# Output transposes ahead of the last attention products, and the matrix of step 0 in six parts through a ring of four buffers

### What is the reference?

```python
h = relu(layernorm(x))
S = adj + I
Rf = S / rowsum(S);  Rb = S / colsum(S)[:, None]
Xf = Xb = Xa = h;  Z = 0
for s in range(2):
    logits = (Xa @ W1) @ W2 @ (Xa @ W3).T
    A = softmax(logits kept where the sorted cumulated softmax is < 0.9, plus one)
    Xf = Rf @ Xf;  Xb = Rb @ Xb;  Xa = A @ Xa
    Z += Xf @ U1[s] + Xb @ U2[s] + Xa @ U3[s]
out = x + layernorm(h + Z) * gamma + beta
```

### Which lines change?

In step 0 the matrix row of a tile comes in six parts of four or five blocks through four buffers; step 1 keeps four parts and two buffers. The buffers of both steps and the output tiles `fin` (used in step 1 alone) share one stretch of memory. The transposes of tile 0's outputs (in step 1 those of `gr` alone) are issued ahead of the last attention products of tile 1, and the copy of that bank comes ahead of the scaling of `xs`. In step 0 tile 1's transposes follow the keys and queries of tile 0. In step 1 the order is: transposes of `xs` 0, graph products 0, transposes of `gr` 1, attended products 0, transposes of `xs` 1, graph products 1, attended products 1; each tile has its half of the bank `op`, and both are copied out after the last product. The scaling of the partial outputs (`scale_parts`) moves into the attention loop.

```diff
-PARTS = 4
-SLAB = [(i * NT // PARTS, (i + 1) * NT // PARTS - i * NT // PARTS) for i in range(PARTS)]
+PARTS = (6, 4)
+RING = (4, 2)
+PART_BLOCKS = [(NT + n - 1) // n for n in PARTS]
+SLAB = [[(i * NT // n, (i + 1) * NT // n - i * NT // n) for i in range(n)] for n in PARTS]
...
-        slab = [sb(f"slab{i}", [P, PART_BLOCKS, P]) for i in range(2)]
+        shared = sb("shared", [P, RING[1] * PART_BLOCKS[1] * P + TILES * 2 * D])
+        def buffers(step):
+            n = PART_BLOCKS[step] * P
+            return [shared[:, i * n:(i + 1) * n].rearrange("p (b n) -> p b n", n=P) for i in range(RING[step])]
+        slab = [buffers(step) for step in range(2)]
...
+        SLABS_BEFORE = PARTS[0] * NT
+        def slab_number(step, pair, a, p):
+            return (SLABS_BEFORE if step else 0) + PARTS[step] * (TILES * pair + a) + p
+        def slab_buffer(step, a, p):
+            return (PARTS[step] * a + p) % RING[step]
+        def slab_load(step, pair, a, p):
+            return (SLABS_BEFORE // RING[0] if step else 0) + PARTS[step] * TILES // RING[step] * pair + (PARTS[step] * a + p) // RING[step] + 1
...
-                        n = PARTS * per_tile(step, pair, a) + p
-                        wait(sp, slab_used, n - 1)
+                        n = slab_number(step, pair, a, p) - RING[step] + 1
+                        if step and isinstance(pair, int) and pair == 0:
+                            n = max(n, SLABS_BEFORE)
+                        wait(sp, slab_used, n)
...
-                        load_slab(0, 0)
-                        load_slab(0, 1)
+                        for p in range(RING[step]):
+                            load_slab(0, p)
...
+                    def turn(a, k=0):
+                        grs = gr[1 - par][a]
+                        n = entries_before(step, g - 1) + TILES * PASSES + a * BANKS_OUT[step] + k
+                        if k == 0:
+                            pe.wait_ge(gr_ready, per_tile(step, g - 1, a) + 1)
+                        if k or step == 0:
+                            pe.wait_ge(xs_ready, per_tile(step, g - 1, a) + 1)
+                        if step == 0:
+                            s = [grs[:, 0:P], grs[:, P:D], xs[a][:, 0:P], xs[a][:, P:D]]
+                        else:
+                            s = [grs[:, b * P:(b + 1) * P] for b in range(4)] if k == 0 else [xs[a][:, 0:P], xs[a][:, P:D]]
+                        transposes(n, ((a * BANKS_OUT[step] + k) % 2, s))
...
+                                if k == PASSES and a == TILES - 1:
+                                    turn(0)
                                 pe.wait_ge(tr_copied, base + a * PASSES + k)
...
+                        def project_graph(a):
+                            wait(pe, op_copied, per_tile(step, g - 1))
+                            pe.wait_ge(tr_copied, base + 2 * a + 1)
+                            for d in range(2 * DH):
+                                wgt = u12[:, d % DH, D:2 * D] if d < DH else u12[:, d % DH, 0:D]
+                                last = pe.matmul(op[:, a * D:(a + 1) * D], pt[0][:, d * P:(d + 1) * P], wgt, start=d == 0, stop=False)
+                            last.then_inc(pt_used, 1)
+                        def project_attended(a):
+                            pe.wait_ge(tr_copied, base + 2 * a + 2)
+                            for d in range(DH):
+                                last = pe.matmul(op[:, a * D:(a + 1) * D], pt[1][:, d * P:(d + 1) * P], u3s[:, d, :],
+                                                 start=False, stop=d == DH - 1)
+                            last.then_inc(pt_used, 1)
...
                         if step:
-                            for a in range(TILES):
-                                turn(a)
-                                project(a)
+                            turn(0, 1)
+                            project_graph(0)
+                            turn(1, 0)
+                            project_attended(0)
+                            turn(1, 1)
+                            project_graph(1)
+                            project_attended(1)
                         elif begin or solve:
-                            for a in range(TILES):
-                                turn(a)
                             keys_and_queries(0)
+                            turn(1)
                             project(0)
...
-                                if step == 0 and end and a == 0 and p == 1:
+                                if step == 0 and end and a == 0 and p == 2:
                                     remainders(1)
...
+                    def scale_parts():
+                        for a in range(TILES):
+                            act.wait_ge(part_loaded[a], 16 * g)
+                            act.activation(part[a][:, D:2 * D], part[a][:, D:2 * D], ACT.Copy,
+                                           scale=ratio[:, bass.ds(TILES * (g - 1) + a, 1)]).then_inc(part_scaled, 1)
...
-                        act.wait_ge(pt_used, op_done(step, g - 1, a))
+                        act.wait_ge(pt_used, op_done(step, g - 1, 1 if step else a))
...
+                                if step and a == 1 and k == PASSES - 2:
+                                    scale_parts()
+                            if a == 1:
+                                copy_bank(base + TILES * PASSES, 0, BLOCKS)
                             act.wait_ge(pt_used, ax_done(step, g - 1, a))
```

More of the change, by code:

```diff
@@ L40 @@
 GROUPS = NT // TILES
-PARTS = 4
-PART_BLOCKS = (NT + PARTS - 1) // PARTS
-SLAB = [(i * NT // PARTS, (i + 1) * NT // PARTS - i * NT // PARTS) for i in range(PARTS)]
+PARTS = (6, 4)
+RING = (4, 2)
+PART_BLOCKS = [(NT + n - 1) // n for n in PARTS]
+SLAB = [[(i * NT // n, (i + 1) * NT // n - i * NT // n) for i in range(n)] for n in PARTS]
 CHUNK = 512
@@ L116, in gnn_program @@
         part = [sb(f"part{a}", [P, 2 * D]) for a in range(TILES)]
-        fin = [sb(f"fin{a}", [P, 2 * D]) for a in range(TILES)]
+        fin = [shared[:, RING[1] * PART_BLOCKS[1] * P + a * 2 * D:RING[1] * PART_BLOCKS[1] * P + (a + 1) * 2 * D] for a in range(TILES)]
         y = [f[:, 0:D] for f in fin]
@@ L202, in gnn_program @@
         q_loaded = [sem(f"q_loaded{a}") for a in range(TILES)]
-        slab_loaded = [sem(f"slab_loaded{i}") for i in range(2)]
+        slab_loaded = [sem(f"slab_loaded{i}") for i in range(RING[0])]
         slab_used = sem("slab_used")
@@ L360, in load_slab @@
                     def load_slab(a, p, step=step, pair=g + 1):
-                        n = PARTS * per_tile(step, pair, a) + p
-                        wait(sp, slab_used, n - 1)
-                        j, blocks = SLAB[p]
-                        sp.dma_start(slab[p % 2][:, 0:blocks, :],
+                        n = slab_number(step, pair, a, p) - RING[step] + 1
+                        if step and isinstance(pair, int) and pair == 0:
+                            n = max(n, SLABS_BEFORE)
+                        wait(sp, slab_used, n)
+                        j, blocks = SLAB[step][p]
+                        i = slab_buffer(step, a, p)
+                        sp.dma_start(slab[step][i][:, 0:blocks, :],
                                      adjt[bass.ds(TILES * pair + a, 1), :, j:j + blocks].rearrange("t p b n -> p (t b) n")
-                                     ).then_inc(slab_loaded[p % 2], 16)
+                                     ).then_inc(slab_loaded[i], 16)
                     def load_queries(a, step=step, pair=g + 1):
@@ L406, in slot @@
                     if begin:
-                        for p in range(2, PARTS):
+                        for p in range(RING[step], PARTS[step]):
                             load_slab(0, p)
@@ L411, in slot @@
                     if begin:
-                        for p in range(PARTS):
+                        for p in range(PARTS[step]):
                             load_slab(1, p)
@@ L573, in slot @@
                             pe.wait_ge(u_loaded, 96)
[L574 to L585, removed]
@@ L587, in project @@
                         def project(a):
                             wait(pe, op_copied, per_tile(step, g - 1, a))
[L589 to L608, removed]
@@ L610, in slot @@
-                        if step:
-                            for a in range(TILES):
-                                turn(a)
-                                project(a)
+                            i = a % 2
+                            pe.wait_ge(tr_copied, base + a + 1)
+                            for d in range(DH):
+                                pe.matmul(op[:, :], pt[i][:, d * P:(d + 1) * P], u12[:, d, :],
+                                          start=d == 0, stop=False, skip_group_check=True)
@@ new lines, in project @@
+                            for d in range(DH):
+                                last = pe.matmul(op[:, 0:D], pt[i][:, (2 + d) * P:(3 + d) * P], u3s[:, d, :],
+                                                 start=False, stop=d == DH - 1, skip_group_check=True)
```

(30 more changed lines are left out.)

### Where does the old version spend its time?

One profiled execution on the slowest core, in us unless ns is written; L12 is line 12 of the kernel. 1 busy time (PEld: TensorE's weight loads), 2 busy tenths in 40 slices (PEclk: granted clock), 3 DMA queues, 4 the chain that ended last, 5 costly groups with the idle time before them and its releaser, 6 DMA issues.

```text
span 2508.0 us, 31186 instructions
## 1 busy us (share of the span) xinstructions
PE 2097.7 (84%) x8746; PEld 1496.2 (60%) x8746; DVE 1989.3 (79%) x5600; ACT 1257.0 (50%) x1782; POOL 167.1 (7%) x223
## 2 busy tenths in 40 slices
PE   2768995999999999806899999595999999999556
PEld 1456774777777778605356755455566567557245
DVE  1378878887778888884788988888889889888882
ACT  3434554555555565403266565444665665675421
POOL 1010000000000000000000001010110011011011
PEclk9988998999999999957999999897999999999887
DMA  4453444344455544100421121020211211211100
GB/s 119 117 139 67 112 103 111 84 108 107 102 123 128 130 109 110 60 0 9 134 72 34 43 68 54 23 61 16 75 37 48 67 42 42 67 54 39 34 18 21
DMA packets 95035, 180.96 MB, mean 72 GB/s; under 512 B 9440, under 2 KB 54944, under 8 KB 94880
## 3 DMA queue, kind: packets, MB, share of 16 engines
q1 hardware_dynamic: 87392, 135.07, 18.4%
q0 software_dynamic: 7488, 44.31, 9.2%
HBM read 158.89 MB, written 20.45 MB: 72 GB/s over the span
## 4 chain that ended last, share of the span: by engine, by line
PE 63%; DVE 18%; DMA 6%; ACT 5%; issue 4%; DVEq 3%; SPq 0%; POOL 0%; POOLq 0%; ACTq 0%
PE sg L656 25%; PE ax L508 21%; DMA slab<-in_adjt 5%; PE tr L486 5%; DVE found L1225 3%; DVE w L1218 3%; PE lg L526 3%; PE lg L527 3%; DVE e L1374 2%; DVE w L1074 2%; PE op L603 2%; ACT pt L718 2%; PE op L595 1%; DVE e L1387 1%; DVEq L990 1%
## 5 line engine op out<-in xcount | busy, mean ns | idle before, releaser
L656 PE MATMUL sg<-feat,slab 128*128 128x257 f32 (+1 forms) x2704 | 901.7, 490 | 45.6 <-DMA slab<-in_adjt 40.6
L656 PEld LDWEIGHTS sg<-feat,slab 128*128 128x128 f32 x2704 | 510.0, 190 | 420.3 <-issue 327.2
L878 ACT ACTIVATE junk<-e,minus_t 128x3327 fp8e4<-128x3327 f32 x144 | 442.1, 3070 | 173.6 <-DVE minus_t L1067 148.0
L718 ACT ACTIVATE pt<-tr 128x512 f32<-128x512 f32 (+1 forms) x442 | 238.4, 557 | 342.8 <-PE tr L486 342.2
L786 ACT ACTIVATE e<-lg 128x512 f32<-128x512 f32 (+1 forms) x350 | 196.4, 566 | 424.8 <-PE lg L527 424.2
L486 PE MATMUL tr<-ident,e 128*128 128x128 f32 x1352 | 204.7, 278 | 239.5 <-DVEq L1395 131.9
L486 PEld LDWEIGHTS tr<-ident,e 128*128 128x128 f32 x1352 | 170.3, 144 | 283.8 <-DVEq L1395 105.4
L508 PE MATMUL ax<-xa,pt 128*128 128x256 f32 x1352 | 329.0, 386 | 6.2 <-ACT pt L718 6.2
L508 PE MATMUL ax<-feat,pt 128*128 128x256 f32 x1352 | 328.2, 385 | 6.4 <-ACT pt L718 6.4
L1074 DVE SCALAR_TENSOR_TENSOR w<-e,tx 128x3327 f32<-128x3327 f32 x84 | 309.5, 3684 | 7.1 <-issue 0.2
L508 PEld LDWEIGHTS ax<-xa,pt 128*128 128x128 f32 x1352 | 248.2, 193 | 41.3 <-ACT pt L718 7.3
(11 more groups left out here) (263 smaller groups left out, 1907.9 us busy)
## 6 DMA issues: line engine op xcount, KB each, us to landing
slab<-in_adjt SPq DMA_DIRECT2D x104, 448.0 KB, 3.4
xa<-in_adjt POOLq DMA_DIRECT2D x52, 832.0 KB, 8.9
slab<-in_adjt SPq DMA_DIRECT2D x104, 384.0 KB, 3.2
part_dram<-part SPq DMA_DIRECT2D x26, 256.0 KB, 4.1
part<-part_dram SPq DMA_DIRECT2D x26, 256.0 KB, 2.7
xa<-in_x SPq DMA_DIRECT2D x1, 3328.0 KB, 15.2
qh<-q_hi SPq DMA_DIRECT2D x52, 64.0 KB, 2.7
ql<-q_lo SPq DMA_DIRECT2D x52, 64.0 KB, 2.8
```

Of the source, the lines that this page charges most:

```text
L656: last = pe.matmul(dst, slab[p % 2][:, b, :], rhs, start=j == 0, stop=False)
L718: act.activation(pt[i][:, 0:blocks * P], tr[i][:, 0:blocks * P], ACT.Copy).then_inc(tr_copied, 1)
L878: act.activation(junk[:, 0:N], es[a][:, 0:N], fn, bias=minus_t[:, a:a + 1], accum_out=into[:, a:a + 1], saturate=False).then_inc(probed, 1)
```

### What were the times without the change?

| | |
|---|---|
| Time, median of 3 (lowest, highest) | 2510.07 us (2509.63, 2513.19) |
| Profiled execution, its time | 2509.82 us |
| Profiled execution, its span | 2508.0 us |
| Mean granted TensorE clock | 0.944 of full |
| TensorE matmuls busy | 2097.7 us (84%) |
| VectorE busy | 1989.3 us (79%) |
| ScalarE busy | 1257.0 us (50%) |
| GpSimd busy | 167.1 us (7%) |
| Memory traffic | 180.96 MB, 72 GB/s over the span |

### What happened to the run time?

New time over old: 0.9862, so faster.

The changed kernel takes 2475.44 us (median of 4 runs, 2473.16 to 2476.34) where the kernel before took 2510.26 us beside it. The ratio is 0.9862, 95% interval 0.9848 to 0.9876: 34.8 us less. The forecast was 2467 us, 43 us less.

A forecast was written before the change was run, and what follows sets the result against it. TensorE was taken to set the pace wherever no VectorE list runs long, with VectorE capping the gain. 2510 less 27 (step 0) less 16 (step 1) gave about 2467 us, range 2453 to 2485.

The forecast's parts named there:

- The loads of step 0: Matrix pieces in step 0: two loads in flight come slightly late; the ring removes TensorE's wait, 27 us over ten pairs.
- The cap by VectorE: Step 0: VectorE takes over beyond 2.95 us a pair, so 2.7 us counted for each of ten pairs, 27 us.
- the early transposes of step 0: Output transposes issued earlier in step 0: 0.3 us a pair, already under VectorE's cap.
- Step 1: 16 us expected: Output products of step 1: new order covers each bank copy, removing waits of 1.7 us a pair; 16 us counted.
- the tail: End of the kernel: nothing counted.
- The rival: ScalarE and VectorE own the period; later copies delay exponentials about half a microsecond in 26 pairs: 2522 us; slower, chance 0.03.

### Why was the prediction right in its direction and 8 us too low?

**Main cause.** The change took two waits out of TensorE's chain, and each was worth its own part. With only the ring of four buffers for step 0 the kernel took 2491.62 us against 2507.97, and with only the new order of the output transposes and products 2492.67 against 2507.97; in spans that is 18.6 and 14.7 us, and both together gave 33.4. TensorE's waits for pieces of the matrix fell from 40.6 to 6.8 us, its 27.6 us of waits for a copied bank went away, and its busy time fell by 20.9 us; against that, 50.0 us came back as waits for VectorE, which rose from 239.5 to 289.5 us. The sum, 32.3 us, is close to the 33.4 us of span, 34.8 us by the medians. The gain stopped short of the 43 us forecast because VectorE's slack, which bounds it, was smaller and more uneven than counted.

**The loads of step 0: right.** The argument was that two loads in flight come late because a load of 3.2 to 3.4 us has the lead of one piece of 3.3 us, and that three parts of lead would do. It held, and by the depth: with the same six parts through two buffers the wait for loads rose to 91.3 us and the time to 2550.59 us (one run). Four buffers of the old, larger pieces were not run, so whether the parts had to be smaller is open. The 320 KB parts took 3.4 us, not the 3.0 us estimated, which the lead of three parts hides. The Trainium skill, in "DMA: Bandwidth & Descriptors", section "Rules for kernel authors", says to issue a DMA early and wait on its semaphore late, so that its fixed cost overlaps; the runs with four and with two buffers, 6.8 and 91.3 us of waiting for the same parts, agree.

**The cap by VectorE: right in kind, and this term was mis-sized.** The prediction let VectorE take over in step 0 after 2.95 us a pair, counted 2.7 us for ten pairs, 27 us, and nothing for the rest. By the twelfth of the 13 attentions of step 0 the kernel was 24.2 us ahead, and that only 3 us are missing is partly luck: the ten pairs gave 20.1 us, 2.0 each, while 3.5 us came ahead of the first attention and 0.6 us in a pair with a long search, where nothing was counted.

The 2.95 us, the mean of 17.7 us in six pairs, was too large. It is the gap ahead of VectorE's first instruction behind the matrix product, and 1.1 us of that gap is no wait for the product. It stands there too where the product was ready long before, here behind a long search in the kernel before:

```profile
442.38 0.23 DVE L997 TENSOR_SCALAR small<-sg 128x1 f32<-128x1 f32 x2 [1.12 <-issue]
```

In a quiet pair of the changed kernel it is the same:

```profile
849.06 0.23 DVE L1033 TENSOR_SCALAR small<-sg 128x1 f32<-128x1 f32 x2 [1.15 <-issue]
```

Without it some 10.8 us of the 17.7 us could be won (17.7 less six times 1.15), 1.8 us a pair, and these six pairs gave 10.4 us.

The mean also hid how uneven pairs are. Eight intervals between attentions, or the start, gave 2.0 to 3.5 us each; four gave 0.6 or less. One of the four is the pair with long lists; another is the last, which starts slowly behind a longer wait (the clock, below). In the two others VectorE has a gap ahead of the threshold that no semaphore explains (5.1 and 4.8 us, in the pairs around them 1.3), so TensorE waited 4.66 and 4.28 us. The kernel before had these gaps too, 4.18 and 4.17 us, and hid them: in those pairs VectorE's gap at the matrix product was still 2.10 and 1.31 us, of which 1.1 us stays. They were readable: the reserve of a pair is not the mean reserve.

**That the early transposes of step 0 are worth 0.3 us a pair, already under that cap: wrong.** They gave 5.8 us of step 0 when made alone, and as much on top of the ring (24.2 against 18.4 us). The cap is no property of VectorE by itself. VectorE waits for the exponentials of ScalarE, and those follow the output copies, which follow TensorE's output products. In the six pairs in question it waited 6.4 us for them with the ring alone and 2.0 us with the transposes as well. In one quiet pair with the ring alone VectorE waited 0.68 us there:

```profile
836.42 0.17 DVE L1060 TENSOR_SCALAR small<-Z 128x2 f32<-128x2 f32 x1 [0.68 <-ACT e L804]
```

With the transposes as well this pair has no such wait, and takes 68.2 us in place of 68.8. What stands across the chain also stands in VectorE's loop.

**Step 1: 16 us expected, about 11 measured.** The wait was bigger than counted: TensorE's own pair went from 90.34 to 88.2 us, 2.1 us and not 1.7, and the tail gave 1.1 us where nothing was counted. But the change was worth less than the sum of pairs. In four of the five intervals between attentions from 1784 to 2228 us VectorE set the pace, 88.6 to 89.3 us, and TensorE had short waits for it (0.28 to 0.90 us). The cap held here as well: between the first and the twelfth attention of step 1 VectorE had waited 13.0 us for the exponentials, and those waits are gone, for 10.1 us of gain. The prediction read 5.5 us of them, in four pairs, 1.4 us a pair, and still went on with 1.7. And where VectorE runs long, TensorE's lead is lost again: the pair that ends at 1575 us gave 1.7 us back and the one that ends at 2347 us gave 2.5 us. The prediction let one or two pairs gain nothing; in fact two pairs also undid what those ahead had gained, because VectorE's own lead had grown less than TensorE's.

**The slot between the steps: left out.** Between the twelfth attention of step 0 and the first of step 1, 2.0 us were given back. The new order has a part in it: there is no matrix product to hide behind, the keys of tile 1 wait for a copied bank where they did not, and the way from the second tile's first transpose to the first output product is 0.5 us longer.

```profile
1156.60 0.71 PE L587 MATMUL lg<-pt,w3s 128*128 128x128 f32 x4 [0.69 <-ACT pt L751]
```

Another 0.7 us is TensorE's slower start behind its wait of 84 us, where the first eight products took 3.75 us against 3.15 and the four transposes behind them 0.74 against 0.60. The last 0.7 us lie in the first matrix product of step 1, which waited 0.6 us longer for its third piece. With the new order alone the slot gave back only 0.3 us (its eight products took 2.53 us), and with the ring alone it won 0.4 us. So most of the 2.0 us is not shown to be a price of the change, and may differ from one execution to the next.

So 27 + 16 = 43 us forecast, against 24.2 - 2.0 + 10.1 + 1.1 = 33.4 us of span: 3 us missing in step 0, 2 between the steps, 5 in step 1.

**The rival, that VectorE and ScalarE own the period and nothing is gained, 2522 us: wrong before the change, and true after it.** An extra reduction of 1.885 us a pair on VectorE, 49.0 us in all, made the kernel before 17.3 us slower and left its quiet pairs at 71.1 and 90.34 us. In the changed kernel the same reduction cost 55.3 us. With it the two kernels take 2526.20 and 2530.74 us: here the change is worth what VectorE has in reserve, and nothing once that is spent. How much that is depends on VectorE's work: with the row maximum taken over half of each row, which changes the output and gives VectorE more slack in a pair but also many more searches, the change was worth 32.9 us (2987.98 to 2955.06 us, one run each), most of it in step 1.

### What carries over to other kernels?

Size a removed wait pair by pair against the other engine's slack in that same pair, not against its mean: a quiet pair gains, a long one takes back the lead, and gaps that were hidden come into sight. Before you read a gap as slack, look how long it is where nothing is waited for, and take that off: here 1.1 us of 2.95. Give loads depth before making them smaller, since it is the lead in time that counts: parts of 256 and 320 KB through two buffers were worse than pieces of 384 and 448 KB through two. And after such a change look at who owns the period; here the next microsecond is VectorE's, and a microsecond added there costs more than one.

### What did the runs show of the hardware?

**A wait of 2.7 us was followed by TensorE's lower clock.** In the changed kernel, after waits of 1.1 to 1.3 us for VectorE the granted clock stayed at 1.00, and the first eight products took 2.00 us. With the added reduction on VectorE and a wait of 2.72 us, the eight transposes still ran at full rate (1.09 us) and the products behind them took 3.59 us, with a mean granted clock of 0.66 over 5 us. In step 1 of the same run the eight products took 1.99 us after a wait of 1.85 us and 3.68 us after one of 2.10 us. In the changed kernel itself the two waits of over 4 us in pairs without a long search show it, here the first:

```profile
574.82 1.92 PE L510 MATMUL tr<-ident,e 128*128 128x128 f32 x8 [4.66 <-DVEq L1431]
...
574.80:578.80 4.00, 3.98 (x14) 3.42 (x15) 2.74 (x19) 1.19 (x2) 0.00 (x0) 0.57 0.00 0
```

The same eight transposes take 1.92 us here and 1.09 us at full clock, so the engine ran at 1.2 GHz in place of 2.4 at the start of the stretch. The Trainium skill, in "TensorE: Matmul & The Clock Gate", section "What's actually happening", gives these two rates and says that the gate follows how busy the engine has been; the trace agrees. The two intervals behind these waits were 69.3 and 70.6 us, against 68.2 to 68.4 us of the quiet ones, so a late VectorE costs its delay and then TensorE's slower start.

**VectorE has a gap of mostly 1.3 us, now and then 2 to 5 us, at one place.** It stands ahead of the first instruction behind the loop over further lists (L1367), and no semaphore explains it. It is there in the kernel before as well (L1331). The gap of 1.1 us ahead of L1033 (L997 before) is of the same kind, behind the branch `dve.If(more)`, and hardly varies (1.12 to 1.15 us where nothing is waited for, once 1.51). What the two are was not tested.
